# The group norm's inverse deviation on ScalarE and DVE in place of GpSimd's power

### What is the reference?

```python
# x: 16 x 512 x 32 x 32, 32 groups of 16 channels, float32
h = (x - mean_g) * rsqrt(var_g + 1e-5) * gn_w + gn_b      # per sample and group
q, k, v = split(qkv_w @ h + qkv_b)                        # 512 channels, 1024 positions
attn = softmax(q.T @ k / sqrt(512))
return x + out_w @ (v @ attn.T) + out_b
```

### What does the change do?

The power on GpSimd is taken out. In its place ScalarE takes the square root of the variance plus epsilon, and then an exponential of a scrap column; DVE takes the reciprocal and makes one Newton step. The variance moves in DVE's list from behind the S4 maxima to before them, and root and spread from behind the fourth V remainder to behind the second subtraction of the maximum.

```diff
 (ScalarE)
+            def group_std_part(n):
+                act.wait_ge(s_gstep, (n - 1) * GSTEP + 2)
+                nc.scalar.activation(group_std[:, :], group_veps[:, :], ACT.Sqrt).then_inc(s_gstd, 1)
+                nc.scalar.activation(exp_scrap[:, :], minus_half[0:GROUPS, 0:1], ACT.Exp).then_inc(s_scrap, 1)
...
                 for i in range(CT):
                     copy_scores(b, P_A22, i, CT + i, CT + i, s_c21)
+                if b + 1 < B:
+                    group_std_part(b + 1)
                 exponential(b, 0, 0)
 (GpSimd)
                 max_all(b, 0)
                 max_all(b, 1)
-                if b + 1 < B:
-                    pool.wait_ge(s_gstep, b * GSTEP + 2)
-                    nc.gpsimd.tensor_tensor(group_rstd[:, :], group_veps[:, :], minus_half[0:GROUPS, 0:1],
-                                            ALU.pow).then_inc(s_grstd, 1)
                 sum_all(b, 0)
 (DVE)
+            def group_root(n):
+                at = (n - 1) * GSTEP + 2
+                dve.wait_ge(s_gstd, n)
+                nc.vector.reciprocal(group_inv[:, :], group_std[:, :]).then_inc(s_gstep, 1)
+                dve.wait_ge(s_gstep, at + 1)
+                nc.vector.scalar_tensor_tensor(group_res[:, :], group_inv[:, :], group_veps[:, 0:1], group_inv[:, :],
+                                               ALU.mult, ALU.mult).then_inc(s_gstep, 1)
+                dve.wait_ge(s_gstep, at + 2)
+                nc.vector.tensor_scalar(group_corr[:, :], group_res[:, :], -0.5, 1.5, ALU.mult,
+                                        ALU.add).then_inc(s_gstep, 1)
+                dve.wait_ge(s_gstep, at + 3)
+                nc.vector.tensor_tensor(group_rstd[:, :], group_inv[:, :], group_corr[:, :],
+                                        ALU.mult).then_inc(s_gstep, 1)
+
             def group_spread(n):
                 channels = [GROUPS, C // GROUPS]
-                dve.wait_ge(s_grstd, n)
                 nc.vector.tensor_copy(group_pair[:, :, 0], group_mv[:, 0:1].to_broadcast(channels)).then_inc(s_gstep, 1)
+                dve.wait_ge(s_gstep, (n - 1) * GSTEP + 6)
                 nc.vector.tensor_copy(group_pair[:, :, 1], group_rstd[:, 0:1].to_broadcast(channels)).then_inc(s_gstep, 1)
...
                     max_step(b, 0, CT + i, CT + i, s_c21, b * 4 + i + 1)
+                if more:
+                    group_variance(b + 1)
                 for i in range(CT):
                     add_scores(b, P_S4, i, 8 + i, s_p2, s_c12)
                     max_step(b, 1, CT + i, i, s_c12, b * 4 + i + 1)
 
-                if more:
-                    group_variance(b + 1)
                 subtract_max(b, 0, 0)
                 subtract_max(b, 0, 1)
+                if more:
+                    group_root(b + 1)
+                    group_spread(b + 1)
                 v_rest(b, 0)
...
                 v_rest(b, 4)
-                if more:
-                    group_spread(b + 1)
                 sum_tree(b, 0)
```

More of the change, by code:

```diff
@@ L75, in attention_kernel @@
         of_group = sb("of_group", [GROUPS, C // GROUPS * NB * 6])
-        group_mv, group_veps, group_rstd = (sb(n, [GROUPS, k]) for n, k in
-                                            (("group_mv", 2), ("group_veps", 1), ("group_rstd", 1)))
+        group_mv, group_veps, group_std, group_inv, group_res, group_corr, group_rstd, exp_scrap = (
+            sb(n, [GROUPS, k]) for n, k in (("group_mv", 2), ("group_veps", 1), ("group_std", 1), ("group_inv", 1),
+                                            ("group_res", 1), ("group_corr", 1), ("group_rstd", 1),
+                                            ("exp_scrap", 1)))
         group_pair = sb("group_pair", [GROUPS, C // GROUPS, 2])
@@ L154, in attention_kernel @@
         s_stats_out, s_stats_in = sem("stats_in_dram"), sem("stats_by_group")
-        s_gstep, s_grstd = sem("group_step"), sem("group_rstd_done")
+        s_gstep, s_gstd, s_scrap = sem("group_step"), sem("group_std_done"), sem("exp_back")
         s_pair_out, s_pair_in = sem("pairs_in_dram"), sem("pairs_spread")
@@ L178, in attention_kernel @@
         s_carrier = sem("wait_carrier")
-        NORM, GSTEP = 8, 4
+        NORM, GSTEP = 8, 8
         def lone_wait(eng, which, count):
```

### Where does the old version spend its time?

How to read it: one execution, slowest core, us unless ns; L and a number is a source line. 1 busy time by engine, 2 the same in 40 slices (tenths; PEclk the granted TensorE clock), 3 DMA queues, 4 the chain that set the end, 5 groups by cost and what they waited for, 6 DMA issues and landing times.

```text
span 2090.6 us, 23149 instructions
## 1 busy us (share of the span) xinstructions
PE 2045.6 (98%) x8956; PEld 1677.4 (80%) x8956; DVE 1612.7 (77%) x1949; ACT 949.6 (45%) x1179; POOL 410.0 (20%) x237
## 2 busy tenths in 40 slices
PE   8799999999999999999999999999999999999998
PEld 6587888878878888887878878788787888878787
DVE  7678678786877878778796787868768787787865
ACT  6444444543445444454444445434454444444451
POOL 1113021130302213021130211303022030211302
PEclk9899999999999999999999999999999999999999
DMA  5203213041230503214032230412305032140313
GB/s 168 82 1 51 82 31 102 1 82 51 37 97 7 125 2 51 82 21 112 1 51 82 31 102 1 81 52 37 96 6 122 6 51 82 21 112 1 51 41 51
DMA packets 88269, 118.37 MB, mean 57 GB/s; under 512 B 47824, under 2 KB 48432, under 8 KB 88160
## 3 DMA queue, kind: packets, MB, share of 16 engines
q1 hardware_dynamic: 68864, 80.98, 12.2%
q0 software_dynamic: 19296, 35.92, 12.1%
HBM read 46.78 MB, written 67.74 MB: 55 GB/s over the span
## 4 chain that ended last, share of the span: by engine, by line
DVE 42%; PE 28%; issue 8%; ACT 7%; DMA 7%; POOL 5%; DVEq 0%; POOLq 0%; SPq 0%
PE ring L262 9%; PE ring L263 9%; PE ring L264 9%; DVE stage L871 5%; DVE r_lo L876 4%; POOL stage L629 4%; DVE stage L839 4%; ACT stage L516 4%; DVE r_lo L822 3%; DVE stage L887 3%; DVE stage L766 3%; DMA inv<-inv_row 3%; DVE r_lo L845 2%; DVE r_lo L881 2%; ACT r_hi L523 2%
## 5 line engine op out<-in xcount | busy, mean ns | idle before, releaser
L262 PE MATMUL ring<-r_hi 128*128 128x512 f32 x1568 | 611.6, 390 | 8.1 <-DVE r_lo L684 8.1
L263 PE MATMUL ring<-r_lo,r_hi 128*128 128x512 f32 x1568 | 611.0, 390 | 0.0
L264 PE MATMUL ring<-r_hi,r_lo 128*128 128x512 f32 x1568 | 610.8, 390 | 0.0
L262 PEld LDWEIGHTS ring<-r_hi 128*128 128x128 f32 x1568 | 294.9, 188 | 69.9 <-DVE r_lo L684 8.9
L264 PEld LDWEIGHTS ring<-r_hi,r_lo 128*128 128x128 f32 x1568 | 294.9, 188 | 61.6
L263 PEld LDWEIGHTS ring<-r_lo,r_hi 128*128 128x128 f32 x1568 | 294.9, 188 | 61.1
L516 ACT ACTIVATE stage<-stage 128x1024 f32<-128x1024 f32 x128 | 135.7, 1060 | 449.8 <-DVE stage L871 448.0
L503 ACT ACTIVATE stage<-ring,keybias 128x512 f32<-128x512 f32 x256 | 171.3, 688 | 202.9 <-PE ring L264 202.9
L637 POOL PARTITION_ALL_REDUCE all_max<-run_max x32 | 57.2, 1787 | 891.1 <-DVE run_max L864 615.9
L262 PE MATMUL ring<-h_hi,g_hi 128*128 128x512 f32 x512 | 201.3, 393 | 2.0 <-DVE run_max L908 1.2
L263 PE MATMUL ring<-h_lo,g_hi 128*128 128x512 f32 x512 | 199.4, 389 | 0.0
(11 more groups left out here) (100 smaller groups left out, 3064.5 us busy)
## 6 DMA issues: line engine op xcount, KB each, us to landing
xs<-x_in SPq DMA_DIRECT2D x64, 512.0 KB, 6.0
out<-xs SPq DMA_DIRECT2D x64, 512.0 KB, 3.2
out<-run_max POOLq DMA_DIRECT2D x86, 256.0 KB, 4.3
out<-spare POOLq DMA_DIRECT2D x42, 256.0 KB, 4.3
inv<-inv_row SPq DMA_DIRECT2D x32, 256.0 KB, 3.9
stage<-stage POOLq DMA_DIRECT2D x3, 512.0 KB, 8.4
stage<-wk SPq DMA_DIRECT2D x4, 256.0 KB, 3.8
stage<-wq SPq DMA_DIRECT2D x4, 256.0 KB, 5.0
```

Of the source, the lines that this page charges most:

```text
L262: nc.tensor.matmul(ps_out, st_hi, m_hi, start=first, stop=False, skip_group_check=goes_on)
L263: nc.tensor.matmul(ps_out, st_hi, m_lo, start=False, stop=False, skip_group_check=goes_on)
L264: return nc.tensor.matmul(ps_out, st_lo, m_hi, start=False, stop=last, skip_group_check=goes_on)
```

### How long did it take before?

| | before |
|---|---|
| time, median of 3 (lowest to highest) | 2090.51 us (2089.49 to 2090.78) |
| profiled execution: its time, its span | 2092.37 us, 2090.6 us |
| granted clock of TensorE, mean | 0.996 |
| busy: TensorE matmul, weight load | 2045.6 us (98%), 1677.4 us (80%) |
| busy: DVE, ScalarE, GpSimd | 1612.7 us (77%), 949.6 us (45%), 410.0 us (20%) |

### What did the forecast say?

TensorE was taken to set the pace, busy 2045.6 of 2090.6 us, waiting on DVE's late A11 and A12 remainders. Saving 12 to 26 us, about 19, gave 2072 us, range 2063 to 2084.

### Faster or slower?

The edit saved 1.3% of the run time.

The changed kernel takes 2064.31 us (median of 4 runs, 2063.72 to 2065.04) against 2090.65 us for the kernel before in the same session: a ratio of 0.9874, 95% interval 0.9857 to 0.9891, or 26.3 us. The profiled execution took 2064.43 us with a span of 2062.3 us. The forecast was 2072 us, 2063 to 2084.

The account below looks back on a forecast made before the run.

Parts of the forecast that it names:

- GpSimd's freed time is worth nothing: On GpSimd, time freed by removing the power, including 10.64 us lost before the following all-reduce, was claimed to save nothing itself.
- The additions are hidden: Before the first exponential and first V remainder, idle 8.75 us on ScalarE and 2.52 us on DVE absorb the new operations.
- The slower way: ScalarE overruns its gap changing functions, DVE stands for the root, exponentials come late: about 2106 us; slower given 0.05.
- DVE's lead: From the sum tree on, DVE runs about 3.5 us earlier; the A11 remainder comes perhaps 3 us earlier.
- a mere exchange of positions: In DVE's list the variance only changes places with the S4 additions, at about the same total.
- The gain: TensorE's waits at the start of the score products shrink, saving about 19 us, or 1.3 us a batch.
- the upper end of the sum: At the score products' start, the saving is at most 26 us, from 26.0 us in 30 weight-load waits.

### Why was the prediction right, and where it was short?

**The main cause.** DVE is what TensorE waited for, 1.85 us in a batch on average, at the last T unit and the first two score products. In the kernel before, DVE stood 3.87 us a batch in its own list for GpSimd's power (58.1 us in 15 waits). Without that wait, and with the small gains told below, it comes 4.8 us earlier, all three of TensorE's waits close, and a batch falls from 126.97 to 125.12 us. Shown from three sides: in the changed kernel, with an unread power back on GpSimd and no wait for it, the time stayed at 2065.5 us; with DVE waiting for that power it was 2083.3 us; with GpSimd free and DVE delayed by five small operations of its own it was 2088.3 us.

**GpSimd's freed time is worth nothing: right.** The power and the 10.64 us behind it lie beside the path. With them back on GpSimd, 6.89 and 6.56 us of waits before the power and the reduction, the kernel lost nothing that can be measured: DVE came 0.23 us later (4.55 in place of 4.78 us earlier than in the kernel before), and of either only the 1.85 us that TensorE had waited count. The sums that GpSimd reduces are inverted only where DVE comes to that step.

**The additions are hidden: right.** The forecast put the root and its change of function into ScalarE's 8.75 us and DVE's small operations, estimated at 1 us, into 2.52 us. They measured 3.55 us from the first table load to the end of the scrap exponential (984.71 to 988.26) and 0.95 us on DVE (994.02 to 994.97), with 4.75 and 1.65 us of idle time left. The slower way, in which ScalarE overran its gap, did not come about. Of these loads the Trainium skill says, in "ScalarE: Activation LUTs", section "What ACT_TABLE_LOAD costs", that one takes about 1283 ns and a drain of about 1380 ns comes on top. The trace agrees on the load, 1.28 us. It shows no drain: the second load starts 0.02 us after the square root ends (986.74 to 986.76), and the scrap exponential 0.02 us after that load.

**DVE's lead: right in kind, a little low.** Expected were 3.5 us from the sum tree on and perhaps 3 at the remainder of A11, the first score product. Measured are, on average, 4.5 at the tree and 4.8 at that remainder (92.09 us from the last maximum of the first half to it before, 87.31 after). The wait for the power gives 3.87 of it, more than the 3.48 of the one batch from which it was forecast; the copies of the pair, now done in idle time, give 0.16; the variance's new place gives 0.45. The rest, about 0.26, comes behind the tree, where the subtraction of the maximum beside GpSimd's reduction of the sums is stretched by 1.79 in place of 2.04 us.

The forecast took the variance's new place as a mere exchange of positions. Alone, in the kernel before, it makes DVE 0.45 us earlier and the kernel 5.5 us faster. In the kernel before, the maximum that ran beside GpSimd's reduction took 1.06 us instead of 0.69:

```profile
998.05 1.06 DVE L864 TENSOR_TENSOR run_max<-run_max,stage 128x512 f32<-128x512 f32 x1
```

With the variance in that place the maxima behind it all took 0.69 us, and the variance's own two steps as long as before, 1.00 and 0.14 us. In the full change this half microsecond adds nothing, since DVE is already earlier than the 1.85 us that TensorE waited.

**The gain: 19 us expected, 26.3 measured; this is the step that was short.** The sum was put together from TensorE's waits on the remainders of A11 and A12 (the second score product), from 12.0 us as idle time of matmuls up to 26.0 us as idle time of weight loads, and the middle was taken. Two things were missing. A third wait, for DVE's scaling of the last T bank, costs as much as the one for A12. And every stop costs about 0.1 us more at the matmul behind it, 0.33 us after its forerunner instead of 0.23. By the starts of the matmuls the loss was 1.8 us in the batch read, 15 times that is 27 us, and 26.3 came back. That the upper end of the sum, 26.0, comes so near to it is chance: in that batch the weight loads' idle rows give 1.23 and 0.52 us where the starts give 0.96 and 0.26, which is 0.53 too much, and the wait at the T bank and the three times 0.1, together 0.56, are left out. The gain exceeded that upper end by 0.3 us; the forecast range held only because its lower end, 2063 us, lay 1.5 us beyond what the sum allowed.

The limit of the gain could also be read beforehand: the 552 matmuls of a batch (96 for T, 168 for S, 96 for V, 192 for the outputs) at 0.2267 us each (81 steps in 18.36 us of an undisturbed stretch at the end of S and in V) are 125.1 us, and the changed kernel's batch is 125.12.

### What carries over to other kernels?

An idle gap on an engine that is not the bottleneck is worth closing if its list, further on, makes the bottleneck wait; the gain is then the smaller of two numbers, how much earlier that engine arrives and how much the bottleneck stood for it. Read the first as a mean over many batches: here one batch gave 4.1 us and fourteen 4.8. Read the second from the spacing of the bottleneck's starts and not from its idle rows, since overlapping instructions cover short stops. Before crediting a freed engine, ask which list holds the step that its result waits for: here the wait in DVE's list was everything and GpSimd's own time nothing.

### What was not expected of the hardware?

- One power of 32 numbers, 0.59 us on GpSimd, cost that engine 17.4 us of standing in a batch before: 6.75 us ahead of it and 10.64 us ahead of the next all-reduce. In the kernel before, 30 instructions named MODIFY_POOL_CONFIG stand at the power and 30 at the reductions of the sums; after the change there are none at the reductions. The first at the power starts at 129.8 us and the power at 137.3 us; the first at a reduction starts at 142.8 us and the reduction at 148.4 us:

```profile
L662 POOLq MODIFY_POOL_CONFIG  x30: 87/88/88, 129.8 to 1907.5; - x30
L642 POOLq MODIFY_POOL_CONFIG  x30: 11/11/11, 142.8 to 1920.6; - x30
```

The Trainium skill, "GPSIMD Engine Reference", section "2.1 Instruction dispatch", has about 6 us for the first call after such a load. The trace agrees roughly, with 7.5 and 5.6 us here, and adds that operations which alternate stand in both directions in every batch. That the standing is such a load is read from these times and was not tested; what fills the rest of the 10.64 us is not shown.
- GpSimd's reduction of the first half's sums slowed DVE in either order. Before, it stretched one subtraction of the maximum from 1.2 to 3.26 us; after, coming earlier, it made two take 4.14 us instead of 2.35. So the loss of about 2 us moved with the reduction, and that the reduction started earlier made DVE faster by 0.25 us only. It does not happen beside every reduction: the subtraction that forms h_lo, already running when the second half's reduction began at 1050.91 us, took 1.20 us. Why one is slowed and the other not was not tested.
- The same aggregation that takes 1.00 us alone adds only 0.90 us when repeated (2.69 us for three, 4.45 us for five up to the sum tree), so delays built from it are smaller than the count suggests.
